# Layer-one K/V units placed inside layer zero, a three-deep K/V ring, and an integer 4-bit layer

### What does this kernel compute?

```python
# layer 0: x += fake_quant(ln(x)) @ fake_quant(ctx); x += attn(ln(x)); then the 4-bit layer
def dequant_gptq(qweight, scales, zeros, groupsize):   # groupsize 128
    q = qweight[k // 8, :] >> (k % 8 * 4)[:, None] & 15
    z = zeros[:, n // 8] >> (n % 8 * 4)[None, :] & 15
    zp = (z.astype(jnp.float32) + 1.0) * s
    return q.astype(jnp.float32) * s[g] - zp[g]
gate, up = x2 @ Wg, x2 @ Wu                            # 512 -> 1376
out = ((gate * sigmoid(gate) * up) @ Wd).astype(jnp.float16)

# layer 1, cross-attention: 32 heads of 128, 4 K/V heads, 8 batches
hidden_states = jnp.concatenate([context, latents], axis=1)   # 512 + 32 rows
q = latents @ Wq
k, v = hidden_states @ Wk, hidden_states @ Wv
attn = softmax(einsum("bqhgd,bkhd->bhgqk", q, k) * scale)
return einsum("bhgqk,bkhd->bqhgd", attn, v) @ Wo
```

### What was edited?

The units of batches 0, 1 and 2 (24 of the 64) are issued in layer 0: units 0 to 5 between the context products and the projections, 6 in the first attention, 7 to 9 around the transposes ahead of the 4-bit layer, 10 to 21 one after each gate/up tile, 22 and 23 after the down product. The K/V ring is three deep, so batches 1 to 5 compute the units of batches 3 to 7, and batches 0, 6 and 7 have none. Half of the output panels is spread over batches 6 and 7 rather than over 7 alone. The loops over batches are unrolled. Gate and up keep their weights as f16 integers (`wint`); each tile is 64 matmuls of 256 columns over 32 rows of the contraction, one bank for each of the four scale groups, and ScalarE, VectorE and GpSimd multiply the four sums by their scales and add them. The packed weights come as 16-bit words once, not as 32-bit words twice, and two nibbles are unpacked at a time. The latents' values reach the ring by DMA. The memory map is new throughout. The core of the diff:

```diff
+RING = 3
+EARLY = RING * 8
...
+WK, WV = 0, 2
+CSEQ = (1, 3, 4, 13, 14, 15, 16, 17)
+QSEQ = tuple(range(5, 13))
+WOSEQ = tuple(range(18, 26))
...
+        def has_unit(b):
+
+            return 1 <= b < B - 2
+
+        def panel_chunks(b, i):
+
+            t = (b - (B - 2)) * NITEM + i
+            if b == B - 3:
+                return range(i, i + 1)
+            if b < B - 3:
+                return range(0)
+            return range(8 + 2 * t, 10 + 2 * t) if t < 8 else range(16 + t, 17 + t)
 
...
+            load_landing(WK, dram["wk"].rearrange("(t p) n -> p t n", p=P))
+            load_landing(CSEQ[0], cT_v[:, 0])
             for b in range(B - 1):
+                if b == B // 2:
+                    sp.wait_ge(lo_done, KT * (WK + 1))
+                    load_landing(WV, dram["wv"].rearrange("(t p) n -> p t n", p=P))
...
+            for n in range(FT0):
+                m, u = gu_tile(n)[0], n % 2
+                pool.wait_ge(act_read, n + 1)
+                pool.wait_ge(up_read, n + 1)
+                pool.tensor_tensor(acc_u[0:m, u], acc_u[0:m, u], acc_x[0:m, u], ALU.add).then_inc(acc_added, 1)
+                pool.wait_ge(acc_added, n + 1)
+                pool.wait_ge(sg0_ready, n + 1)
+                pool.tensor_tensor(prod0[0:m, u], sg0[0:m, u], acc_u[0:m, u], ALU.mult).then_inc(prod0_ready, 1)
+                if n >= 1:
+                    product_lo(n - 1)
+                for part in range(3):
+                    if 1 <= n < 1 + NJ:
+                        scale_weights(n - 1, part)
+            product_lo(FT0 - 1)
...
+            def integers(i, js):
+                for j in js:
+                    act.wait_ge(pair_ready, 2 * i + j % 2 + 1)
+                    pairs = (pair_e, pair_o)[j % 2][i].bitcast(U8).rearrange("p (n two) -> p n two", two=2)
+                    act.activation(wint[i][:, j], pairs[:, :, j // 2], ACT.Identity, bias=unbias)\
+                       .then_inc(wint_ready, 1)
...
+            for n in range(FT0):
+                m, u, banks = gu_tile(n)[0], n % 2, GU_BANKS
+                act.wait_ge(gu0_ready, n + 1)
+                if n >= 2:
+                    act.wait_ge(prod0_ready, n - 1)
+                act.activation(acc_x[0:m, u], ps[0:m, banks[3], TOK:2 * TOK], ACT.Identity, scale=sT[0:m, 1, n, 3:4])\
+                   .then_inc(act_read, 1)
+                act.activation(acc_g[0:m, u], ps[0:m, banks[0], 0:TOK], ACT.Identity, scale=sT[0:m, 0, n, 0:1])\
+                   .then_inc(acc_begun, 1)
+                act.activation(acc_u[0:m, u], ps[0:m, banks[0], TOK:2 * TOK], ACT.Identity, scale=sT[0:m, 1, n, 0:1])\
+                   .then_inc(acc_begun, 1)
+                if n >= 1:
+                    silu_of(n - 1)
+                if n >= 2:
+                    product_hi(n - 2)
+                if n == 0:
+                    integers(2, ORDER[3:4])
+                if n < KT:
+                    split_hi_of(CSEQ[2], range(n, n + 1))
+                if 3 <= n < 3 + NJ:
+                    j = ORDER[n - 3]
+                    act.wait_ge(wf_ready, 3 * (n - 3 + 1))
+                    act.activation(wd_hi[:, j], wf[:, (n - 3) % 2], ACT.Copy, scale=WS).then_inc(wd_half, 1)
+                if n >= FT0 - KT:
+                    split_hi_of(QSEQ[0], range(n - FT0 + KT, n - FT0 + KT + 1))
+                early(10 + n)
+            silu_of(FT0 - 1)
+            product_hi(FT0 - 2)
+            product_hi(FT0 - 1)
+
+            for t in range(NT):
...
+            def unpack_even(i):
+
+                if i == 2:
+                    dve.wait_ge(wint_ready, NJ)
+                link(dve.tensor_scalar(pair_e[i], raw[i], NIBBLES, None, ALU.bitwise_and))
+                dve.tensor_tensor(pair_e[i], pair_e[i], zoff[i], ALU.add).then_inc(pair_ready, 1)
+
+            def unpack_odd(i):
+
+                link(dve.tensor_scalar(pair_o[i], raw[i], 4, NIBBLES, ALU.logical_shift_right, ALU.bitwise_and))
+                dve.tensor_tensor(pair_o[i], pair_o[i], zoff[i], ALU.add).then_inc(pair_ready, 1)
...
+            def group_sum(i, n, g, acc):
+
+                m, u = gu_tile(n)[0], n % 2
+                return dve.scalar_tensor_tensor(acc[0:m, u], ps[0:m, GU_BANKS[g], i * TOK:(i + 1) * TOK],
+                                                sT[0:m, i, n, g:g + 1], acc[0:m, u], ALU.mult, ALU.add)
 
             for n in range(FT0):
-                dve.wait_ge(sg0_ready, n + 1)
-                if n >= 2:
-                    dve.wait_ge(in0_ready, n - 1)
-                dve.tensor_tensor(prod0[:, n % 2], sg0[:, n % 2], ps[:, 2 + n % 4, TOK:2 * TOK], ALU.mult)\
-                   .then_inc(prod0_ready, 1)
-                if n >= 1:
-                    product_lo(n - 1)
-                if n == 0:
-                    unpack_zeros(2)
-                elif n <= NJ:
-                    unpack_weights(2, n - 1)
-                elif 6 <= n < 6 + NJ:
-                    j = n - 6
-                    dve.wait_ge(wd_half, j + 1)
-                    dve.scalar_tensor_tensor(wd_lo[:, j], wf[2][:, j], WS, wd_hi[:, j], ALU.mult, ALU.subtract)\
+                dve.wait_ge(acc_begun, 2 * n + 1)
+                dve.wait_ge(act_read, n + 1)
+                link(group_sum(0, n, 1, acc_g))
+                link(group_sum(0, n, 2, acc_g))
+                group_sum(0, n, 3, acc_g).then_inc(gate_done, 1)
+                dve.wait_ge(acc_begun, 2 * n + 2)
+                link(group_sum(1, n, 1, acc_u))
+                group_sum(1, n, 2, acc_u).then_inc(up_read, 1)
+                if n < KT:
+                    split_lo_of(CSEQ[2], range(n, n + 1))
...
+            def context_unit(u, bank):
+
+                b, i = divmod(u, NITEM)
+                w = half_of(CSEQ[b])
+                for k in range(KT):
+                    cols = slice((i % 4) * P, (i % 4 + 1) * P)
+                    if i < NKV:
+                        r = three(ps[:, bank, :], wk_hi[:, k, cols], wk_lo[:, k, cols], split_hi[w][:, k],
+                                  split_lo[w][:, k], k == 0, k == KT - 1)
+                    else:
+                        r = three(ps[:, bank, :], split_hi[w][:, k, cols], split_lo[w][:, k, cols], wv_hi[:, k],
+                                  wv_lo[:, k], k == 0, k == KT - 1)
+                r.then_inc(unit_ready, 1)
+
+            def early(u):
+
+                if u % NITEM == 0:
+                    pe.wait_ge(lo_done, KT * (CSEQ[u // NITEM] + 1))
+                if u == NKV:
+                    pe.wait_ge(lo_done, KT * (WV + 1))
+                if u >= 2:
+                    pe.wait_ge(unit_lo, u - 1)
+                context_unit(u, 6 + u % 2)
+
...
+            early(0)
+            both_halves(NT, NT)
+            context_pair(0)
+            early(1)
+            context_pair(1)
+            early(2)
+            early(3)
             transpose_tile(1, 0)
-            keep_warm(7, 2)
+            context_pair(2)
+            early(4)
+            context_pair(3)
             pe.wait_ge(w2_in[0], 16)
             pe.wait_ge(xt_hi_done, NT + 1)
...
             def gate_up0(n, cols=slice(0, TOK)):
+                m, ws = gu_tile(n)
                 for i in range(2):
-                    for j in range(NJ):
-                        r = pe.matmul(ps[:, 2 + n % 4, i * TOK + cols.start:i * TOK + cols.stop],
-                                      wf[i][:, j, n * P:(n + 1) * P], xT[:, j, cols],
-                                      start=(j == 0), stop=(j == NJ - 1))
+                    for h, x_half in enumerate((xT_hi, xT_lo)):
+                        for j in range(NJ):
+                            for g in range(NG0):
+                                rows = slice(g * GP, (g + 1) * GP)
+                                r = pe.matmul(ps[0:m, GU_BANKS[g], i * TOK + cols.start:i * TOK + cols.stop],
+                                              wint[i][rows, j, ws], x_half[rows, j, cols],
+                                              start=(h == 0 and j == 0), stop=(h == 1 and j == NJ - 1))
                 return r
 
+            early(7)
             transpose_tile(2, 0)
-            keep_warm(7, 2)
-            pe.wait_ge(wf_ready, 2 * NJ)
-            pe.wait_ge(xt_hi_done, NT + 2)
-            gate_up0(0, tile0)
+            early(8)
             transpose_tile(2, 1)
-            gate_up0(1, tile0)
-            pe.wait_ge(xt_lo_done, NT + 2)
-            gate_up0(0, tile1).then_inc(gu0_ready, 1)
-            gate_up0(1, tile1).then_inc(gu0_ready, 1)
-            for n in range(2, FT0):
-                if n >= 4:
-                    pe.wait_ge(prod0_ready, n - 3)
+            early(9)
+            pe.wait_ge(wint_ready, 2 * NJ)
+            both_halves(5, 5)
+            for n in range(FT0):
+                if n >= 1:
+                    pe.wait_ge(act_read, n)
+                    pe.wait_ge(up_read, n)
                 gate_up0(n).then_inc(gu0_ready, 1)
+                early(10 + n)
             pe.wait_ge(wd_ready, NJ)
```

(149 more changed lines are left out.)

776 lines of the change are left out of this document (391 added, 385 removed).

### What does the profiler show before the change?

The page is one execution under the profiler, slowest core; times in us unless marked ns, Lnnn a source line. Parts: engine busy times, 40 slices in busy tenths (PEclk is TensorE's granted clock), DMA queues, the critical chain, the costliest instruction groups (busy, mean ns, idle before and its releaser), DMA issues.

```text
span 648.9 us, 10966 instructions
## 1 busy us (share of the span) xinstructions
PE 593.9 (92%) x4008; PEld 370.0 (57%) x4008; DVE 433.6 (67%) x863; ACT 324.8 (50%) x696; POOL 114.2 (18%) x115
## 2 busy tenths in 40 slices
PE   1878758999999989999999999999999999969997
PEld 0367528884468865555555555555555554459643
DVE  5468994996538766667666666566666798388325
ACT  4902301253446656566566566656657676435300
POOL 1016771420000001111111111111111121220000
PEclk9999567999999999999999999999999999989999
DMA  7990000035042650010200102020030361872000
GB/s 272 388 379 2 3 0 2 1 130 185 10 130 71 198 186 2 1 65 2 66 0 3 62 0 65 0 65 0 0 129 1 105 203 52 347 267 87 2 0 34
DMA packets 27186, 56.99 MB, mean 88 GB/s; under 512 B 1584, under 2 KB 4144, under 8 KB 27024
## 3 DMA queue, kind: packets, MB, share of 16 engines
q1 hardware_dynamic: 26576, 56.51, 24.9%
q10 hardware_dynamic: 576, 0.01, 0.0%
HBM read 55.99 MB, written 0.52 MB: 87 GB/s over the span
## 4 chain that ended last, share of the span: by engine, by line
PE 59%; DVE 23%; issue 6%; ACT 5%; SPq 4%; DMA 2%; POOL 1%; DVEq 0%; ACTq 0%
PE ps L1274 17%; PE ps L1276 15%; PE ps L1275 15%; SPq L351 4%; DVE mem L1074 3%; PE ps L1515 3%; PE ps L1391 2%; DVE mem L1001 2%; DVE mem L970 2%; DMA mem<-in_gate_z 2%; DVE mem L1102 2%; PE ps L1615 2%; ACT mem L682 2%; DVE mem L893 2%; ACT mem L627 1%
## 5 line engine op out<-in xcount | busy, mean ns | idle before, releaser
L1274 PE MATMUL ps<-mem 128*128 128x512 f16 (+3 forms) x880 | 274.7, 318 | 8.6 <-DVE mem L1105 2.7
L1275 PE MATMUL ps<-mem 128*128 128x512 f16 (+3 forms) x880 | 277.3, 317 | 0.0
L1276 PE MATMUL ps<-mem 128*128 128x512 f16 (+3 forms) x880 | 270.2, 317 | 0.0
L1274 PEld LDWEIGHTS ps<-mem 128*128 128x128 f16 (+2 forms) x880 | 86.5, 98 | 85.6 <-DVE mem L1105 17.9
L1276 PEld LDWEIGHTS ps<-mem 128*128 128x128 f16 (+2 forms) x880 | 86.6, 98 | 55.3
L1275 PEld LDWEIGHTS ps<-mem 128*128 128x128 f16 (+2 forms) x880 | 86.1, 99 | 49.9 <-issue 0.7
L477 POOL TENSOR_SCALAR mem<-mem 128x544 f32<-128x544 f32 x64 | 50.8, 794 | 326.6 <-DVE mem L1082 326.5
L1015 DVE SCALAR_TENSOR_TENSOR mem<-ps,mem 128x512 f16<-128x512 f32 x64 | 44.0, 688 | 60.9 <-ACT mem L627 60.9
L682 ACT ACTIVATE mem<-ps,mem 128x544 f32<-128x544 f32 x64 | 45.7, 715 | 53.8 <-DVE mem L1077 53.8
L627 ACT ACTIVATE mem<-ps 128x512 f16<-128x512 f32 x64 | 38.1, 595 | 63.2 <-PE ps L1276 62.0
L1001 DVE SCALAR_TENSOR_TENSOR mem<-mem 128x512 f16<-128x512 f32 x96 | 64.7, 713 | 3.0 <-ACT mem L499 2.9
(11 more groups left out here) (167 smaller groups left out, 604.5 us busy)
## 6 DMA issues: line engine op xcount, KB each, us to landing
mem<-in_wo SPq DMA_DIRECT2D x9, 1024.0 KB, 5.3
mem<-in_ctxT SPq DMA_DIRECT2D x8, 1024.0 KB, 5.4
mem<-in_wq SPq DMA_DIRECT2D x8, 1024.0 KB, 5.1
mem<-in_ctx SPq DMA_DIRECT2D x7, 1024.0 KB, 14.2
mem<-in_ffn_gate SPq DMA_DIRECT2D x1, 2496.0 KB, 9.1
mem<-in_ffn_up SPq DMA_DIRECT2D x1, 2496.0 KB, 14.7
mem<-in_ffn_down SPq DMA_DIRECT2D x1, 2304.0 KB, 9.2
mem<-in_wq SPq DMA_DIRECT2D x1, 2048.0 KB, 15.4
```

Source lines behind the costliest of these rows:

```text
L1274: pe.matmul(dst, l_hi, r_hi, start=first, stop=False)
L1275: pe.matmul(dst, l_hi, r_lo, start=False, stop=False)
L1276: return pe.matmul(dst, l_lo, r_hi, start=False, stop=last)
```

### What were the times without the change?

| what | value |
|---|---|
| median of 3 runs | 649.99 us (649.13 to 650.33) |
| profiled execution, its own time | 650.47 us |
| span of its profile | 648.9 us |
| mean granted TensorE clock | 0.970 of full speed |
| PE busy | 593.9 us, 92% |
| VectorE busy | 433.6 us, 67% |
| ScalarE busy | 324.8 us, 50% |
| GpSimd busy | 114.2 us, 18% |

### What was expected?

TensorE was taken to set the time from the 4-bit layer on. 26 us gained in the batch loop and 4 before it gave 650 - 26 - 4 = 620 us, stated as 622 us, range 604 to 645 us.

### What happened to the run time?

New time over old: 0.989, so faster.

The kernel takes 643.21 us (median of 4 runs, 640.8 to 643.48) against 649.88 us before (also of 4 runs; 649.99 over the first three): ratio 0.989, 95% interval 0.9865 to 0.9916. It is faster, clear of the noise, by about 7 us where 28 were forecast; that is 1.1%, less than the 2% from which a change counts as faster rather than the same. The time lies near the upper end of the forecast range of 604 to 645 us. The profiled execution is the fastest of the four (640.8 us) and has a span of 639.0 us.

The account below looks back on a forecast made before the run.

Parts of the forecast that it names:

- The mechanism: From the 4-bit layer on: 24 units, 62 us of matmuls, leave the part where TensorE is saturated.
- what stands ahead of the batch loop: Batch 0's 20 us, plus 6 from the earlier layer start, less 18 for gate/up, less some 4 of other units: 4 us gained.
- The cheaper unpacking lets this layer start about 6 us earlier.: Ahead of the 4-bit layer, where TensorE waits for VectorE's unpacking of weights: the layer starts about 6 us earlier.
- I take 1.7 us a tile.: Gate and up as integers: 768 f16 matmuls of 256 columns, products in different row groups overlap, 1.7 us a tile.
- The way to a slower kernel that the forecast feared: Gate/up: row groups do not overlap, a tile costs 6.8 us, kernel near 683 us; chance of slower 0.10.
- I estimate 5.2 us, 62 us for twelve: 18 us more than before.: Gate/up tile with its unit: 4.3 us, but seven reads drain the four banks first, so 5.2 us; 18 us more in all.
- Batch 0's units: The 8 units of batch 0, ahead of the batch loop, go in full: about 20 us less.
- 3.3 us an item instead of about 4.8 for batch 0, and about 3.9 for batches 6 and 7.: Batch loop: items without a unit hang on transposes, ScalarE copy and VectorE subtraction; 12 + 7 + 7 = 26 us gained.

### Why was the prediction wrong in size and right in direction?

The forecast was 622 us, 28 us less than before; measured were 643.21 us, 7 us less. The mechanism was right: matmuls left the part of the kernel that TensorE bounds, and that part got shorter, by more than forecast. The sum failed in what stands ahead of the batch loop, forecast as 4 us shorter and measured as 24 us longer.

**The main cause of the small gain.** The batch loop gained 33.7 us, and 24.1 us of it were given back before the loop, by new waits in the stages that took the moved units up. Against the forecast, 11 us were lost before the first gate/up tile, 4 us in the gate/up stage, and 13 us between it and the loop. Of the last, 8 us have one cause that one edit removes, in SyncE's queue, and it is the largest loss that a run isolates: the nine copies that bring the latents' values to the ring stood between the second and the third query panel's loads. The queue waited 81.2 us for the latents, then issued nine copies at 0.6 us each (5.7 us), and only then, at 215.9 us, the third panel, which needed another 5.7 us to land. TensorE stood for 5.5 us, and its granted clock was 0.66 from 220 to 230 us. With the copies issued after the last panel and nothing else changed, the third panel's load was issued at 176.6 us, the loop began 8.0 us earlier, and the kernel took 636.09 us (ratio 0.9784 to before). The forecast had no term for this queue.

**"The cheaper unpacking lets this layer start about 6 us earlier."** Wrong by 11 us: the first gate/up tile starts 4.9 us later (in other runs that change nothing ahead of it 3.2 to 5.1 us later). The unpacking no longer holds TensorE up, as forecast: ahead of the first tile TensorE is busy for 14.5 of 15 us, and the distance from the last context product to the first tile fell from 68.6 to 58.2 us. But the context stage, which the sum left as it was without a reason, ends 15.3 us later (last context product 32.7, then 48.0 us). Giving the six early units one matmul of twelve left its end at 48.1 us; loading a quarter of the three early 1 MB transfers moved it to 46.2 us; both together to 42.0 us. The engines' fixed order ties a context batch to the unit ahead of it, so room on TensorE alone was no room. How much the units' matmuls cost alone stays open, as without them the granted clock fell to 0.59 from 40 to 50 us (1.00 with them). The last 9 us were not isolated: the splits on ScalarE and VectorE ahead of the context rows and this lower clock are both on that trace.

**"I take 1.7 us a tile."** Near: 1.93 us, so the four row groups do overlap (768 matmuls of 256 columns in 23.9 us). The way to a slower kernel that the forecast feared, no overlap and 6.8 us of matmuls a tile, did not come.

**"I estimate 5.2 us, 62 us for twelve: 18 us more than before."** This is a tile with its unit, held up by the draining of the four banks. Right in kind and a little small: seven of the eleven steps between tiles are 5.4 to 5.5 us, the four in which the down matrix is scaled and split 5.9 to 7.0 us, and from the first to the last product it is 65.7 us instead of 43.6, 22 us more and not 18. What ends last is the drain of the one bank set, 3.5 us after 1.93 us of matmuls, and not the unit: with one of twelve matmuls left in each of the stage's twelve units the kernel took 651.51 us, slower than with them, as the clock of the stage fell from 0.97 to 0.75; with two of VectorE's five sums left out the stage took 61.9 us and the kernel 637.72 us. The Trainium skill, in "TensorE: Matmul & The Clock Gate", section "HAM oscillation — how this bites in real kernels", describes a kernel whose matmul groups run at the lower clock because TensorE waits between them; the run with one of twelve matmuls left in these units agrees, with 3.2 us of idle ahead of each tile and 3.3 instead of 1.93 us a tile. The Trainium skill also has, on its page "PSUM — Partial Sum Buffer", section "PSUM bank collisions raise a hardware error", that products of different row tiles must not write one bank at once; no run here shows that. By their size alone the four groups' sums take four banks, as gate and up of one group fill 512 columns.

**Batch 0's units.** Taken as 20 us off in full, with some 4 us of other units put back: 16 us less between the last gate/up product and the first item. It was 2.9 us less (95.0, then 92.1 us); with the nine copies moved it is 83.8 us, 11.2 us less. The stall in the query panels hid 8 us; the last 5 us are not isolated.

**"3.3 us an item instead of about 4.8 for batch 0, and about 3.9 for batches 6 and 7."** Mixed, and better in the sum: 3.6 us an item in batch 0 (28.6 us), 3.7 in batch 6 (29.3 us), 3.4 in batch 7. An item without a unit hangs on the round of transposes, ScalarE's copy and VectorE's subtraction, as forecast: TensorE waits 1.1 and 1.7 us for the subtraction in batch 0's items. Batches with units also gained 0.7 us each (3.4 us for five), which the forecast had left at zero; the loops were unrolled and the copies of the latents' values went to the DMA engines, and the runs do not tell these two apart. In all 34 us instead of 26; without these 8 us that the forecast had too low, the kernel would have gained nothing, so the total of 7 us is partly two misses that offset each other.

### What carries over to other kernels?

Moving matmuls from a stage that TensorE bounds into one where it has room pays by what the bounded stage loses, but room on TensorE is not room in the stage: read in which order the other engines, and the queue that issues the transfers, must pass by the moved work. A small transfer that must wait belongs, in a queue that issues in order, behind the large loads that do not depend on it; here nine copies of 32 KB and the wait in front of them cost as much as the whole change gained. Work that fills a forced wait can be worth more than nothing, if the idle time would lower TensorE's clock. The same clock spoils an experiment that takes matmuls away: look at the granted clock before reading "no gain" as "no cost".

### What did the runs show that I had not expected?

- Fewer matmuls made the kernel slower: 132 matmuls less in the gate/up stage, 8.3 us more, with the granted clock of the stage at 0.75 instead of 0.97 and a tile's 64 matmuls at 3.3 us instead of 1.93.
- A SyncE issue of a 32 KB copy within on-chip memory took 0.59 to 0.60 us, and nine of them 5.66 us, in which the next load could not be issued.
- A 5.5 us stand of TensorE in the query panels was followed by matmuls starting 0.21 to 0.22 us apart where they had been 0.11 us apart (256 columns): half clock, 1.2 GHz, granted 0.66 over 220 to 230 us.
- Two hidden costs were not additive at the end of the context stage: 0 us with thin units, 1.8 us with thin loads, 6.0 us with both, where runs without an edit there differ by up to 1.9 us. The thin units also lowered the granted clock of the stage, to 0.59 from 40 to 50 us.
